# Expert gates of a mixture computed for all groups in a program of their own

## What was changed

The sixteen gate operations a group leave the group's program. A new VectorE program computes the gates of all 16 groups, with three operations a group over all eight experts at once: a compare of the indices with 0 to 7, a multiply by the weights, and a reduce over the 64 entries. Its results stay in one buffer for all groups. The loads have four buffers of their own and no longer wait for the group's attention; they wait for the last groups of the first layer's projection, and from the fifth on for the gates four groups back. All order strings of the phases "one" and "last" are new; in VectorE's the 16 steps of the new program (digit 7) stand among the steps of the first 78 expert tiles.

```diff
         "dve":
-            "... n_x.n var.h z.h h_gate h_acc.0 h_acc.1 h_acc.2 ..."
+            "... n_x.n var.h z.h h_acc.0 h_acc.1 h_acc.2 ..."
...
+    "gates": {
+        "dve":
+            "h_gate",
+    },
...
@@ ORDER, "last", "dve", the part that holds the new program @@
+            "...213300712307021702317210373210730127213071037012732066673017107"
+            "012721037230123100323211321302003..."
...
-        self.gt = v3(m(tag + "gt", 8 * NT)[:, :], NT)
         self.h = [m(f"{tag}h{i}_", 2 * W)[:, :] for i in range(2)]
-        self.cx = v3(m(tag + "cx", 64 * NT)[:, :], NT)
-        self.it = v3(m(tag + "it", 64 * NT, I32)[:, :], NT)
-        self.pr = v3(m(tag + "pr", 64 * NT)[:, :], NT)
+
+class GateBufs:
+    def __init__(self, m, m2):
+        self.cx = [v3(m(f"gcx{i}_", 64 * NT)[:, :], NT) for i in range(NS)]
+        self.it = [v3(m(f"git{i}_", 64 * NT, I32)[:, :], NT) for i in range(NS)]
+        self.gt = m("ggt", NG * NT * 8)[:, :].rearrange("p (g t e) -> p g t e", g=NG, t=NT)
+        self.eq = m2("geq", 512 * NT)[:, :].rearrange("p (t e k) -> p t e k", t=NT, e=8)
...
+        def dve_gates(e):
+            o = own["dve"]
+            for G in range(NG):
+                yield
+                e.wait_ge(*l_ci.landed(G))
+                if G:
+                    e.wait_ge(*sig.at(G - 1, "h_gate"))
+                e.tensor_tensor(GB.eq, bc(GB.it[G % NS], 2, 8), bc(bc(c("iota", 0, 8), 1, NT), 3, 64), ALU.is_equal).then_inc(*o.inc())
+                e.wait_ge(*o.now())
+                e.tensor_tensor(GB.eq, GB.eq, bc(GB.cx[G % NS], 2, 8), ALU.mult).then_inc(*o.inc())
+                e.wait_ge(*o.now())
+                e.tensor_reduce(GB.gt[:, G, :, :], GB.eq, AX, ALU.add).then_inc(*sig.inc(G, "h_gate"))
+            yield
...
         def dve_xattn1(e, s, G):
...
-            e.wait_ge(*l_ci.landed(G))
-            for x_ in range(8):
-                e.scalar_tensor_tensor(out=B.pr, in0=B.it, scalar=float(x_), in1=B.cx, op0=ALU.is_equal, op1=ALU.mult).then_inc(*o.inc())
-                e.wait_ge(*o.now())
-                e.tensor_reduce(B.gt[:, :, x_], B.pr, AX, ALU.add).then_inc(*(o.inc() if x_ < 7 else sig.inc(G, "h_gate")))
-                if x_ < 7:
-                    yield
-                    e.wait_ge(*o.now())
-            yield
             e.wait_ge(*sig.at(G, "h_gate"))
...
-                        i = e.scalar_tensor_tensor(out=acc[:, t, :], in0=psW(s, u % 2)[:, 128 * t:128 * t + 128], scalar=B.gt[:, t, x_:x_ + 1],
+                        i = e.scalar_tensor_tensor(out=acc[:, t, :], in0=psW(s, u % 2)[:, 128 * t:128 * t + 128], scalar=GB.gt[:, G, t, x_:x_ + 1],
                                                    in1=acc[:, t, :], op0=ALU.mult, op1=ALU.add)
...
-        def sp_ctx(e, s):
-            B = MB[s]
-            yield
-            for G in range(s, NG, NS):
-                e.wait_ge(*sig.at(G, "n_x", "n"))
-                e.dma_start(B.cx, ctxk[W * G:W * (G + 1), :].rearrange("(t p) k -> p t k", p=128)).then_inc(*l_ci.inc(G))
-                e.dma_start(B.it, itok[W * G:W * (G + 1), :].rearrange("(t p) k -> p t k", p=128)).then_inc(*l_ci.inc(G))
+        def sp_ctx(e):
+            yield
+            for k in range(NG - NS, NG):
+                e.wait_ge(*sig.at(k, "q_fo"))
+            for G in range(NG):
+                if G >= NS:
+                    e.wait_ge(*sig.at(G - NS, "h_gate"))
+                e.dma_start(GB.cx[G % NS], ctxk[W * G:W * (G + 1), :].rearrange("(t p) k -> p t k", p=128)).then_inc(*l_ci.inc(G))
+                e.dma_start(GB.it[G % NS], itok[W * G:W * (G + 1), :].rearrange("(t p) k -> p t k", p=128)).then_inc(*l_ci.inc(G))
                 yield
...
-                     + [posts(e, s, dve_post0, dve_post1) for s in range(2)] + [halves(dve_route, e)])
+                     + [posts(e, s, dve_post0, dve_post1) for s in range(2)] + [halves(dve_route, e), dve_gates(e)])
```

More of the change, by code:

```diff
@@ L140 @@
         "dve":
-            "var.n z.n n_v.n a_p.n.0.0 a_p.n.0.1 a_p.n.1.0 a_p.n.1.1 a_on.n n_x.n var.h z.h h_gate h_acc.0 h_acc.1 h_acc.2 h_acc.3 h_acc.4 h_acc.5 "
-            "h_acc.6 h_acc.7 var.g z.g q_lg.g",
+            "var.n z.n n_v.n a_p.n.0.0 a_p.n.0.1 a_p.n.1.0 a_p.n.1.1 a_on.n n_x.n var.h z.h h_acc.0 h_acc.1 h_acc.2 h_acc.3 h_acc.4 h_acc.5 h_acc.6 "
+            "h_acc.7 var.g z.g q_lg.g",
         "pool":
@@ L165 @@
         "pe":
-            "110032231131330002223103102200001111001100333301103221220130120310201220120102102010123312132103203200032132132131213230303030210121220100321003030332"
-            "021122110121001031202202212311231021310320100221231231133203303200312012121200000133032012301131230011230013201303223112201102120132003213103100312213"
-            "203233002311132303202212133133232223100100222030323033002011103331010103031022110221301201203022123121020120120012121332133223232120130111330032032322"
@@ L169 @@
[L169 to L172, removed]
@@ L173 @@
-            "102112210201200331320132312322321331031110320320320321231300300320023202310312100000130311332112103212012303003311321122223231233032313032200122123023"
-            "1331231020030201223010310313132002100221103211310232310223212033233132311312312212332332301321210301312323231023",
-        "act":
[L176 to L183, removed]
@@ L184 @@
-        "dve":
[L185 to L193, removed]
@@ L194 @@
-        "pool":
[L195 to L199, removed]
+            "230011322220003133110310321200001111001100222201102102033133012201201203103010201201213123312301302302321321321311200330303203202221011101300302333211"
@@ new lines @@
+            "221101201013032213320220300121102102331330303132203122020123131312320230301223130110313230020112112100302103102212203003220302102331331123220130132023"
+            "002133133000213231102030231113233010112223332220010021023033000003110130101010010110221220102121102122033210003312132131210332032030132023121112300230"
+            "200030330213232100320030210113232331301221011210030131223232223102101230133103133022322013021020031032311320230223101001012031202112310121130133010202"
+            "121122120003213210300322223202013313323321211232111322213110000332322030310010303203203030033300110113033101023222113121010210001221212331323123131233"
@@ new lines @@
+            "123012303200213032132132030020300311030231231200110220103033133110110211201202303211311310310220022122102313213130303023002203210120112310330031011231"
+            "031120312313220310311010012312300022331201001311223232332230132032111311222233233233100012302302323032222001111033320221013033012101201313010101010101"
+            "221221120120330300223232132123211133223232032320323203103103213212013220030000032131132133012212003013123322022312012113233130330132023212002121313312"
+            "3232302120310031130231230020201001230113210133122322130023032113311231031302202233233123013021023010312322330123",
@@ new lines @@
+        "act":
+            "033101222220003133110303112030321122310200110011021233220210330120130012001213120013000232111113223300322032220101011033013332121122010120231032203130"
+            "102132103233210323032200132313113220230201313011330020112110221003102212203003032210123313312223013203002331331000213210203023111330010101222333002022"
+            "102012111023233211030131330310220012201023310012003031213120103200113201012130022003032213022021003301133211333210122010102231322133122103230130321023"
+            "322030010233103110322023201001011203211211203113301002212112122032130020203022302033013312321122300311100222311103303222031111032320332210211333020210"
+            "133310302323130021300033121332131213012030021130201113200230030223102032210011033113331101210120021312311233120302200312212113302002330230201012331103"
+            "003101112301123132233101101001232302200313010011223232330223101132003102122123333203010101213232323101122211033322210333202123023133203102210012123312"
+            "001030032311211123232023023201031322010221203013001033210333012012210321232312310212331233210332032200132311313223220103103013312002001212001132022311"
+            "332100323032311211303123202233332130102110023322330123",
@@ new lines @@
+        "dve":
+            "122330012022100320302311033311103210033020113222112300110000111102201021222103320123333201201330012003120131123000010322001113012021033201113123222100"
+            "012202321211213332300313133232223030010211213003133100200332221111322330320202103132101333321220201132301313022300112200330022330112011211330002202230"
+            "003000331331101001112212310133200302220233311221002221030110121033222200303311031033311130101221021022201020213323210000330302010303103211013200030111"
+            "122130011221321001033022212200223320032112112030333313313232223030112120103330312122332110110223330322022313110120231203203311200001122311003023203110"
```

(86 more changed lines are left out.)

3 lines of the change are left out of this document (removed).

## The computation

```python
def _L1_xattn_ref(x, weights, ensembles, proj_in, proj_out):
    E = proj_in.shape[0]
    h = jax.nn.relu(jnp.einsum('edi,bsi->bsed', proj_in, x))
    o = jnp.einsum('eid,bsed->bsei', proj_out, h)
    onehot = jax.nn.one_hot(ensembles, E, dtype=x.dtype)
    gate = jnp.einsum('bks,bkse->bse', weights, onehot)
    return jnp.einsum('bsei,bse->bsi', o, gate)
...
x = x + _L1_attn_ref(_layernorm(x, axis=-1), ...)
x = x + _L1_xattn_ref(_layernorm(x, axis=-1), ctx_512, itok_BxS2xS_0_7, L1_xattn_proj_in, L1_xattn_proj_out)
x = x + _L1_ffn_ref(_layernorm(x, axis=-1), ...)
```

## Baseline

| | |
|---|---|
| median of 3 runs | 2428.37 us (2422.92 to 2435.89) |
| the profiled execution | 2432.1 us, its span 2430.0 us |
| TensorE (PE) | 2002.4 us busy, 82% |
| TensorE weight loads (PEld) | 1647.6 us, 68% |
| VectorE (DVE) | 1669.7 us, 69% |
| ScalarE (ACT) | 1240.3 us, 51% |
| GpSimd (POOL) | 1144.5 us, 47% |
| chain that ended last | PE 53%, DVE 27%, issue 7%, POOL 6%, ACT 3% |
| DMA | 147.46 MB, mean 61 GB/s |

### One profiled run, no edit

The page is one execution under the profiler, slowest core; times in us unless marked ns, Lnnn a source line. Parts: engine busy times, 40 slices in busy tenths (PEclk is TensorE's granted clock), DMA queues, the critical chain, the costliest instruction groups (busy, mean ns, idle before and its releaser), DMA issues.

```text
span 2430.0 us, 66802 instructions
## 1 busy us (share of the span) xinstructions
PE 2002.4 (82%) x27020; PEld 1647.6 (68%) x27020; DVE 1669.7 (69%) x4619; ACT 1240.3 (51%) x2820; POOL 1144.5 (47%) x1392
## 2 busy tenths in 40 slices
PE   5889978999889998889996949866988979968761
PEld 3767757777677766767775748864777768858661
DVE  5587787888778787787699852227998888752122
ACT  5456774667656777467662514432433434424331
POOL 2774246642476324763355454337554313134445
PEclk8999999999999998999998979986899989979886
DMA  3000000000000000000000069951000000059872
GB/s 136 5 5 2 2 2 5 5 3 1 2 6 4 2 2 2 6 4 2 25 14 19 3 161 342 314 179 26 19 25 15 12 12 15 27 165 293 266 222 82
DMA packets 98051, 147.46 MB, mean 61 GB/s; under 512 B 32016, under 2 KB 72464, under 8 KB 97488
## 3 DMA queue, kind: packets, MB, share of 16 engines
q1 hardware_dynamic: 88656, 124.55, 15.9%
q0 software_dynamic: 9088, 18.63, 3.2%
HBM read 126.55 MB, written 16.58 MB: 59 GB/s over the span
## 4 chain that ended last, share of the span: by engine, by line
PE 53%; DVE 27%; issue 7%; POOL 6%; ACT 3%; another core or an unknown queue 3%; DMA 0%; POOLq 0%; DVEq 0%; SPq 0%; ACTq 0%
PE PS L2030 6%; PE PS L2014 6%; PE PS L1037 3%; PE PS L1533 3%; PE PS L1539 3%; PE PS L651 3%; DVE mx L1031 2%; PE PS L1002 2%; DVE P L1033 2%; PE PS L1044 2%; PE PS L637 2%; PE PS L1052 2%; PE PS L1102 2%; DVE zo L613 2%
## 5 line engine op out<-in xcount | busy, mean ns | idle before, releaser
L2043 ACT ACTIVATE wh<-PS,we 128x128 f32<-128x128 f32 x624 | 175.2, 375 | 270.4 <-PE PS L2014 185.5
L1927 POOL DMA_INDIRECT wx<-x,INV x156 | 149.3, 957 | 229.2 <-PE PS L2021 183.4
L2030 PE MATMUL PS<-we,wh 128*128 128x128 f32 x1248 | 180.1, 289 | 54.7 <-DVE wxT L2060 41.0
L1031 DVE TENSOR_REDUCE mx<-PS 128x8 f32<-128x512 f32 x256 | 174.7, 683 | 48.0 <-PE PS L1013 34.0
L617 POOL TENSOR_TENSOR xrs<-xrs,Cs 128x2 f32<-128x2 f32 x112 | 80.1, 715 | 266.7 <-DVE xrs L609 264.5
L2030 PEld LDWEIGHTS PS<-we,wh 128*128 128x128 f32 x1248 | 162.7, 201 | 63.3 <-DVE wxT L2060 47.2
L2014 PE MATMUL PS<-wxT,we 128*128 128x128 f32 x1248 | 177.9, 292 | 32.5 <-DVE wxT L2060 13.6
L1037 PE MATMUL PS<-Cs,P 128*128 128x128 f32 x1024 | 157.9, 287 | 39.0 <-ACT P L1427 31.8
L2014 PEld LDWEIGHTS PS<-wxT,we 128*128 128x128 f32 x1248 | 164.9, 207 | 34.9 <-DVE wxT L2060 14.8
L1033 DVE TENSOR_TENSOR P<-PS,mx 128x512 f32<-128x512 f32 x256 | 176.9, 691 | 8.8
L1554 ACT ACTIVATE eh<-PS 128x256 f32<-128x256 f32 x256 | 96.7, 383 | 155.7 <-PE PS L1533 147.4
(11 more groups left out here) (349 smaller groups left out, 5513.0 us busy)
## 6 DMA issues: line engine op xcount, KB each, us to landing
we<-in_wf SPq DMA_DIRECT2D x78, 578.0 KB
we<-in_wl SPq DMA_DIRECT2D x78, 578.0 KB
yf<-wy SPq DMA_DIRECT2D x78, 64.0 KB
ys<-wy SPq DMA_DIRECT2D x78, 64.0 KB
x<-X SPq DMA_DIRECT2D x32, 128.0 KB
R<-in_wa SPq DMA_DIRECT2D x1, 3072.0 KB, 14.9
wx<-x,INV POOLq DMA_INDIRECT x156
X<-in_x SPq DMA_DIRECT2D x4, 512.0 KB, 15.1
```

Source lines behind the costliest of these rows:

```text
L1031: e.tensor_reduce(A.mx[r], S3, AX, ALU.max).then_inc(*o.inc())
L1927: e.indirect_dma_start(out=WB[s].x[n_ % 2], out_offset=None, in_=x1[half_of(q)], in_offset=bass.IndirectOffsetOnAxis(ap=INV[half_of(q)][:, ...
L2030: i = e.matmul(ps(s, 0)[:, 0:128], B.h[:, 128 * f:128 * f + 128], w[:, 644 + 128 * f:772 + 128 * f], f == 0, f == 3)
L2043: i = e.activation(B.h[:, 128 * f:128 * f + 128], ps(s, 1)[:, 128 * f:128 * f + 128], ACT.Relu, bias=w[:, 512 + f:513 + f])
```

## Expected

The prediction took TensorE alone to bound the mixture's stage once VectorE was lighter. It summed -28 us there and +9 us among the first expert tiles to -19 us: 2409 us, range 2386 to 2434.

## Measured

The edit cost 0.59% of the run time.

| | before | after |
|---|---|---|
| median | 2428.37 us (29 runs) | 2442.56 us (29 runs) |
| ratio to before, 95% interval | | 1.0059 [1.0045, 1.0073] |
| span of the profiled execution | 2430.0 us | 2440.6 us |
| VectorE busy | 1669.7 us | 1638.6 us |
| TensorE busy | 2002.4 us | 1997.7 us |

What follows compares the result with a forecast made beforehand.

Steps and rivals of the forecast that it cites:

- a lighter VectorE shortens the mixture's stage by what TensorE idles there: Mixture's stage, 1700 to 2110 us: 82.5 us of VectorE work removed, TensorE alone bounds it; counted as 28 us less.
- the moved gates cost about 9 us among the first tiles: First expert tiles, 1440 to 1620 us: 59 us of VectorE mostly fills idle time; loads and held-up tiles cost 9 us.
- The feared other side: Tile stage: 16 blocks of 3.7 us on VectorE might each stop TensorE for 2 us; slower given 0.13.
- the sum had only two terms, -28 and +9: Whole kernel: mixture's stage -28 us, tile stage +9 us, together -19 us, giving 2409 us.
- The way named to the slower side: Tile stage: TensorE stops plus half-rate ctx rows (14 us) cost about 46 us against 28 given back: 2446 us; slower 0.13.

## Review

### Why the prediction was wrong

**The main cause: the change also re-made the order of all other work, and that costs more than the gates save.** The order of instructions on each engine is a fixed string here, and the change carries new strings for both phases. Ratios here are to the kernel before, run beside each kernel. With the moved gates and the new order kept only between the first expert tile and the second layer's last logits, and the old order ahead of that and behind it, the kernel took 2421.78 us (ratio to before 0.9964 [0.9945, 0.9984]); with the new order everywhere it took 2442.56 us (1.0059 [1.0045, 1.0073]). So the new order of the other stages costs about 23 us (0.95%), and the rest of the change, gates and order of the middle together, is worth some 9 us in the kernel's favour. What the new order of the middle would give with the gates in their old place was not measured.

**Where the order costs.** In the last stage (78 expert tiles and the gathers, no gate in either kernel) the stretch from the last logits to the end took 288, 292 and 295 us in three traces with the old order and 302, 305, 306, 309 and 310 us in five with the new one. Put alone into the kernel before, the new order of that stage gave 2438.43 us, ratio 1.0038 [1.0015, 1.0060]; taken out of a changed kernel whose order ahead of the tiles was already old, it moved the ratio from 1.0036 to 0.9964. That is 9 to 17 us, shown both ways. Ahead of the first tile, that tile's first matmul starts at 1435 to 1439 us in the five traces with the old order, at 1443 with the old order in phase one alone, and at 1449 and 1455 with the new. In run times the old order there gave 0.2% back (some 6 us; ratio 1.0036 against 1.0059), and the old order in phase one alone gave as much, with intervals that overlap, so the traces show this part and the times only lean that way.

**Near in size, but only in part by the way described: a lighter VectorE shortens the mixture's stage by what TensorE idles there.** I had sized it at 28 us, by TensorE becoming 96% busy, as it was in the last 110 us of the stretch that I read, where its granted clock was 1.00 and not 0.95. The stretch from the first gather to the last logits shrank from 512.5 to 489.3 us, 23 us, though 82 us of VectorE work left it. The mixture's matmuls went from 30% to 36% of the chain of waits, but TensorE was no more than 85% busy (418 of 489 us, 427 of 512 before), and only 14 of the 23 us came out of its idle time. The other 9 us came out of its busy time, at a granted clock of 0.92 instead of 0.90; with the old order ahead of the tiles and in the last stage it was 16 us of 27, at 0.93, for the same number of matmuls. Nothing in the sum stood for that. A condition went unsaid too: the gain needs an order made for it. With the gate steps merely cut out of the old strings the same stretch shrank by 9 us.

**Right in number, in part by luck: the moved gates cost about 9 us among the first tiles.** That stage grew by 9.5 us (190.9 to 200.4), and each of the three operations took 1.22 us as read from an operation of that size. With the gate operations and their loads left out altogether, under the same order, the stage still took 195 us, so by single traces some 5 us are the gates' and the rest is not. The feared other side, 16 blocks of VectorE that each stop TensorE for 2 us, did not come with the new order: 51 more busy microseconds of VectorE cost 5. With the gates put into the old strings the same stage took 211.5 us, 21 us more, so this price too depends on the order.

**The step that failed: the sum had only two terms, -28 and +9.** The prediction treated the new strings as a means to place the gates among the tiles and priced nothing for the stages that they re-order without need. The missing terms are +13.5 us ahead of the first tile and +10.8 us in the last stage, by the two traces, with +9.5 us for the tiles and -23.2 us for the mixture's stage: 13.5 + 9.5 - 23.2 + 10.8 = 10.6 us, against a difference of spans of 10.6. The way named to the slower side (2446 us) came near the measured 2442.56, but for the wrong reason: without any gate work the kernel still took 2439.56 us, ratio 1.0037 [1.0021, 1.0052].

**How an order can cost at all.** An engine takes its instructions as they stand. In the changed kernel VectorE ran the routing's operations from 1339.7 to 1358.9 us, while an attention's softmax step stood behind them; ScalarE and through it TensorE waited for that step (timeline of the changed kernel, idle before in brackets):

```profile
1358.77 0.17 DVE L1924 COPY PG<-GK 128x32 f32<-128x32 f32 x1
1358.86 0.68 DVE L1041 TENSOR_REDUCE mx<-PS 128x8 f32<-128x512 f32 x1
...
1359.57 0.69 DVE L1043 TENSOR_TENSOR P<-PS,mx 128x512 f32<-128x512 f32 x1
...
1360.30 0.63 ACT L1437 ACTIVATE P<-P 128x512 f32<-128x512 f32 x1 [15.82 <-DVE P L1043]
...
1360.98 1.11 PE L1047 MATMUL PS<-Cs,P 128*128 128x128 f32 x4 [16.33 <-ACT P L1437]
```

The kernel before has such a wait too, of 16.8 us on ScalarE, so this one is not the loss; it shows its kind. The Trainium skill, page "Perfetto Trace Analysis", section "Tensor Engine Instruction (MATMUL, LD_WEIGHTS)", says of the engines' execution queues that "ACT/DVE/GPSIMD are strict FIFO", first in, first out. The trace agrees: the step began at 1358.86 us, right behind the last routing operation, and TensorE stood idle for 16.33 us until what followed from it. Which waits of this kind make up the loss of the last stage was not found; that it is a property of the whole string is argued, not shown.

### What to carry to other kernels

Where the order of instructions is fixed by hand or by a search, a change that comes with a new order is two changes: price the moved operations stage by stage, and then ask of every stage that the operations do not touch why its order should change. Stages of which nothing moved are the cheapest test: in both traces they should have the same length, but for the few microseconds by which two traces of the same order differ (up to 8 us here, so take several traces or the run times), and if not, join the old order of those stages with the new one of the others. Removing work from an engine beside the bottleneck is worth far less than the work (23 of 82 us here), and less than half of that (9 us) if the order is not made anew for it; count the bottleneck's idle time and, apart from it, what its granted clock may give back.

### What the runs showed that was not expected

- Some 51 us of VectorE operations in blocks of 3.7 us, with 2.1 MB of loads in rows of 256 bytes beside weight loads at a DMA share of 0.9, lengthened the tile stage by only 5 us (195 to 200 us) where the order was made for them. The Trainium skill, page "DMA: Bandwidth & Descriptors", section "Specifications", asks for at least 512 bytes a transfer for full rate; that stage moved 274 GB/s with and without these loads, so none of these runs shows a cost of the short rows by itself.
- The granted clock of TensorE goes with the order: over the last stage it was 0.81 to 0.83 in the three traces with the old order and 0.78 to 0.80 in the five with the new one, for the same matmuls. TensorE was busy 174 to 179 us there with the old order and 176 to 182 us with the new one, and idle 112 to 118 us and 123 to 130 us, so most of the difference in length is idle time.
